# Key folding of the first attention with high and low weights stacked in 128 rows

**Trace summary.** One profiled execution on the slowest core, in us unless ns is written; L12 is line 12 of the kernel. 1 busy time (PEld: TensorE's weight loads), 2 busy tenths in 40 slices (PEclk: granted clock), 3 DMA queues, 4 the chain that ended last, 5 costly groups with the idle time before them and its releaser, 6 DMA issues. The chain is left out here.

```text
span 1027.5 us, 14623 instructions
## 1 busy us (share of the span) xinstructions
PE 899.9 (88%) x4735; PEld 697.6 (68%) x4735; DVE 568.6 (55%) x1067; ACT 334.4 (33%) x604; POOL 422.9 (41%) x339
## 2 busy tenths in 40 slices
PE   4999997888599999999949968898389798999996
PEld 3899896886466666667738966777278654556654
DVE  5777887557344434443479877668767541222221
ACT  3343442321033333343334435344144321112211
POOL 4686784002368887774402230630350005022232
PEclk9999999897699999998969979899579899999998
DMA  8312110019535534656520010100000195122211
GB/s 307 118 54 79 43 43 1 1 39 397 212 63 88 82 75 79 151 75 153 183 82 1 1 37 1 37 1 1 11 1 1 53 427 191 52 42 41 40 29 11
DMA packets 38593, 84.81 MB, mean 83 GB/s; under 512 B 9741, under 2 KB 27533, under 8 KB 36014
## 3 DMA queue, kind: packets, MB, share of 16 engines
q1 hardware_dynamic: 22062, 64.56, 17.9%
q0 software_dynamic: 16176, 19.31, 11.4%
q10 hardware_dynamic: 288, 0.07, 0.0%
HBM read 71.23 MB, written 20.68 MB: 89 GB/s over the span
## 5 line engine op out<-in xcount | busy, mean ns | idle before, releaser
L2503 PE MATMUL ffn_GU<-ffn_W,ffn_XTB 128*128 x252 | 91.2, 485 | 1.3 <-DVE ffn_XTB L2411 0.7
L1808 POOL DMA_INDIRECT out_x<-ffn_YB,ffn_XB x23 | 35.8, 1557 | 120.6 <-DVE ffn_YB L1936 118.6
L1987 PE MATMUL ffn_GU<-ffn_W,ffn_XTB 128*128 x184 | 85.0, 605 | 0.1
L2213 POOL DMA_INDIRECT kept_MARKED<-scratch_rows,kept_IDX x63 | 62.5, 992 | 51.7 <-DMA scratch_rows<-ffn_WEIGHT 32.8
L2395 DVE TENSOR_TENSOR ffn_GB<-ffn_GU,ffn_BIAS 128x352 f32<-128x352 f32 x63 | 33.1, 525 | 87.5 <-PE ffn_GU L2503 79.7
L2503 PEld LDWEIGHTS ffn_GU<-ffn_W,ffn_XTB 128*128 128x128 f32 x252 | 43.7, 191 | 34.0 <-issue 19.8
L2534 PE MATMUL ffn_DN<-ffn_W,ffn_HT 96*128 x252 | 64.8, 379 | 0.0
L2014 PE MATMUL ffn_DN<-ffn_W,ffn_HT 128*128 (+1 forms) x248 | 58.8, 380 | 2.0 <-issue 1.2
L2251 ACT ACTIVATE ffn_HG<-ffn_GB 128x176 f32<-128x176 f32 x63 | 22.1, 350 | 117.1 <-DVE ffn_GB L2395 88.8
L1925 DVE COPY ffn_XTB<-ffn_XP 128x256 f32<-128x256 f32 x23 | 9.8, 425 | 89.7 <-PE ffn_XP L1996 89.7
L345 POOL TENSOR_TENSOR attn_RP<-attn_RP,attn_RS 128x512 f32<-128x512 f32 x32 | 40.8, 1295 | 44.3 <-DVE attn_RS L508 44.3
(11 more groups left out here) (505 smaller groups left out, 2478.3 us busy)
## 6 DMA issues: line engine op xcount, KB each, us to landing
ffn_W<-in_f_w SPq DMA_DIRECT2D x9, 1536.0 KB, 6.4
ffn_W<-in_f_w SPq DMA_DIRECT2D x16, 608.0 KB, 17.2
attn_W<-in_L_pairs SPq DMA_DIRECT2D x7, 1088.0 KB, 4.9
scratch_rows<-in_rows_empty SPq DMA_DIRECT2D x1, 2967.0 KB, 13.2
ffn_XB<-scratch_rows SPq DMA_DIRECT2D x23, 129.0 KB, 2.1
ffn_BIAS<-in_f_bias SPq DMA_DIRECT2D x1, 2816.0 KB, 16.8
kept_STAGE<-in_f_w SPq DMA_DIRECT2D x1, 2048.0 KB, 8.6
kept_STAGE<-in_L_pairs SPq DMA_DIRECT2D x2, 768.0 KB, 6.0
```

The source lines that it names most:

```text
L1808: pool.indirect_dma_start(out[:, :], bass.IndirectOffsetOnAxis(ap=XB[:, i % NB, D:D + 1].bitcast(I32), axis=0), YB[:, i % 3, :], None, bou ...
L1987: last = pe.matmul(GU[:, m, :], x, weights(e, k * 2 * HID3 + m * HID3, HID3), start=k == 0, stop=k == KD - 1)
L2213: pool.indirect_dma_start(XB[:, i % NB, :], None, DR["rows0"][:, :], bass.IndirectOffsetOnAxis(ap=IDX[:, i:i + 1], axis=0)).then_inc(rows_ ...
L2503: last = pe.matmul(GU[:, n % 2, 0:2 * HID], XTB[:, i % 2, k * P:(k + 1) * P], flat[:, bass.ds(e * WIDTH0 + k * 2 * HID, 2 * HID)], start=k ...
```

**Old kernel.**

- median of 3 runs: 1022.82 us (1022.66 to 1023.95)
- the profiled execution's own time: 1029.35 us
- its span in the profile: 1027.5 us
- mean granted TensorE clock: 0.923
- TensorE matmul busy (whole span): 899.9 us, 88%
- VectorE, ScalarE, GpSimd busy (whole span): 568.6 us, 334.4 us, 422.9 us
- 60 to 160 us: TensorE matmul, VectorE, ScalarE, GpSimd busy: 100.00, 79.36, 39.65, 73.83 us
- distance of two steps (VectorE's first product, 98.99 and 118.15 us): 19.16 us

**Computes.**

```python
q_hk = (hidden_q @ Wq.T).reshape(Bv, Sv, H, K)                  # 256 -> 16 heads x 128
q_big = _apply_rope(jnp.einsum('bshk,hkq->bshq', q_hk, w_kc_q), sin_q, cos_q)   # 192
kv_r = _apply_rope(kv_c, sin_k[None], cos_k[None])              # the context, 64 channels
q_r = jnp.einsum('bshq,hqr->bhsr', q_big, W_qr)
k_r = jnp.einsum('bld,hdr->bhlr', kv_r, W_kr)
scores = jnp.einsum('bhsr,bhlr->bhsl', q_r, k_r)
attn = jax.nn.softmax(scores, axis=-1)
ctx_c = jnp.einsum('bhsl,bld->bhsd', attn, kv_r)
ctx_lat = jnp.einsum('bhsd,hkd->bhsk', ctx_c, w_kc_kv)          # then @ Wo.T
```

**Modification.** G is one buffer in place of a high and a low one. W_kr of each head stands twice side by side in the host's layout, so that the folding gives the same 64 rows of G twice, for both heads in its columns. ScalarE writes all 128 rows as high part, and VectorE then overwrites rows 64 to 127 with the low part. The keys are made by two matmuls of 256 columns for each block: G against KV's high part (whose 128 rows hold the context twice), and G against KVZ, which holds KV's low part in rows 0 to 63 and zeros below. The three blocks' results stand in TR at once, and four ScalarE instructions of 32 rows place them into U, whose other places were cleared once.

```diff
-                G = split(ctx, "G", [P, 2 * CQ])
+                G = sbuf(ctx, "G", [P, 2 * CQ], F32R)
+                KVZ = sbuf(ctx, "KVZ", [P, B * L], F32R)
...
+                FOLDED = TR[:, :, :].rearrange("p a n -> p (a n)")[:, 0:3 * B * L]
+                u_cleared = sem(ctx, "u_cleared")
...
# gpsimd
+                        pool.memset(U[:, :, :, :].rearrange("p t b l -> p (t b l)"), 0.0).then_inc(u_cleared, 1)
...
+                            pool.wait_ge(kvb_cleared, 3)
                             rope.wait(pool)
-                            pool.wait_ge(kvb_cleared, 2)
+                            rope.inc(pool.tensor_copy(KVZ[0:64, :], KV[1][0:64, :].bitcast(F32)))
+                            rope.wait(pool)
...
# scalar
                         def key_value_weights(p):
-                            for k in range(2):
-                                src, dst = gy_slot(k, p, 0)
-                                act.wait_ge(gy_ps, 2 * p + k + 1)
-                                act.activation(dst, src, ACT.Copy).then_inc(gy_hi, 1)
-
-                        def keys(p, t):
-                            act.wait_ge(keys_ps, 3 * p + t + 1)
-                            act.activation(U[:, t, :, :].rearrange("p b l -> p (b l)"), TR[:, t % 2, :], ACT.Copy).then_inc(keys_out, 1)
+                            act.wait_ge(gy_ps, 2 * p + 1)
+                            act.activation(G[:, :], TR[:, 0, 0:2 * CQ], ACT.Copy).then_inc(gy_hi, 1)
+                            act.wait_ge(gy_ps, 2 * p + 2)
+                            act.activation(y_slot(p, 0), TR[:, 1, 0:D], ACT.Copy).then_inc(gy_hi, 1)
+
+                        def keys(p):
+                            act.wait_ge(keys_ps, p + 1)
+                            for q in range(4):
+                                rows, j = slice(32 * q, 32 * q + 32), q % 2
+                                act.activation(U[rows, :, :, L * j:L * j + L].rearrange("p t b l -> p (t b) l"),
+                                               FOLDED[rows, :].rearrange("p (n l) -> p n l", l=L), ACT.Copy).then_inc(keys_out, 1)
...
                             if not last:
                                 high(p + 1, 0)
-                            keys(p, 0)
-                            keys(p, 1)
+                            if age < 1:
+                                act.wait_ge(u_cleared, 1)
+                            keys(p)
                             if not last:
                                 high(p + 1, 1)
                                 high(p + 1, 2)
-                            keys(p, 2)
-                            if not last:
                                 query_weights(p + 1)
...
# vector
                         def key_value_weights(p):
...
+                            dve.wait_ge(gy_hi, 2 * p + 1)
+                            dve.tensor_tensor(G[64:P, :], TR[64:P, 0, 0:2 * CQ], G[64:P, :].bitcast(F32), ALU.subtract).then_inc(gy_lo, 1)
+                            dve.wait_ge(gy_hi, 2 * p + 2)
+                            dve.tensor_tensor(y_slot(p, 1), TR[:, 1, 0:D], y_slot(p, 0).bitcast(F32), ALU.subtract).then_inc(gy_lo, 1)
...
+                        dve.memset(KVZ[:, :].bitcast(F32), 0.0).then_inc(kvb_cleared, 1)
...
# tensor
-                        def keys(p, t, first=False):
-                            if first and t == 0:
-                                pe.wait_ge(kvb_ready, 4)
-                            if t == 0:
-                                pe.wait_ge(gy_lo, 2 * p + 2)
-                            if t == 2:
-                                pe.wait_ge(keys_out, 3 * p + 1)
-                            mm3(pe, TR[:, t % 2, :], both(lambda i: G[i][:, P * t:P * (t + 1)]), both(lambda i: KVB[i][:, :, :].rearrange("p b l -> p (b l)"))).then_inc(keys_ps, 1)
+                        def keys(p, first=False):
+                            if first:
+                                rope.wait(pe)
+                            pe.wait_ge(gy_lo, 2 * p + 2)
+                            for t in range(3):
+                                at, to = slice(P * t, P * (t + 1)), FOLDED[:, t * B * L:(t + 1) * B * L]
+                                pe.matmul(to, G[:, at], KV[0][:, :], start=True, stop=False)
+                                last = pe.matmul(to, G[:, at], KVZ[:, :], start=False, stop=True)
+                            last.then_inc(keys_ps, 1)
...
# score and score_rest wait for keys_out 4 * p + 4, turn for 4 * p + 12
...
                             query(p, 1, age < 1)
-                            keys(p, 0, age < 1)
-                            keys(p, 1)
+                            keys(p, age < 1)
                             query(p, 2)
-                            keys(p, 2)
...
# pairs, the host's layout
-        w[p, rows, O_KR + DC * j:O_KR + DC * (j + 1)] = W_kr[h].T
+        w[p, rows, O_KR:O_QR] = np.tile(W_kr[h].T, (1, 2))
```

More of the change, by code:

```diff
@@ L301, in made, with y_slot @@
                     return QB[:, 2 + h, 0:KD * CQ].rearrange("p (c i) -> p c i", i=32)
-                def gy_slot(k, p, part):
-                    return (TR[:, 0, 0:2 * CQ], G[part][:, :]) if k == 0 else (TR[:, 1, 0:D], Y[part][:, bass.ds(p * D, D)])
+                def y_slot(p, part):
+                    return Y[part][:, bass.ds(p * D, D)]
                 def steps(eng, step):
@@ L631, in key_value_weights @@
                             last.then_inc(gy_ps, 1)
-                        def keys(p, t, first=False):
-                            if first and t == 0:
-                                pe.wait_ge(kvb_ready, 4)
-                            if t == 0:
-                                pe.wait_ge(gy_lo, 2 * p + 2)
-                            if t == 2:
-                                pe.wait_ge(keys_out, 3 * p + 1)
-                            mm3(pe, TR[:, t % 2, :], both(lambda i: G[i][:, P * t:P * (t + 1)]), both(lambda i: KVB[i][:, :, :].rearrange("p b l -> p (b l)"))).then_inc(keys_ps, 1)
+                        def keys(p, first=False):
[7 more added lines that the diff above has]
+                            last.then_inc(keys_ps, 1)
                         def score(p, g, first=False):
                             pe.wait_ge(rope_add, ADDS * p + 2 * (g + 1))
-                            pe.wait_ge(keys_out, 3 * p + 2)
+                            pe.wait_ge(keys_out, 4 * p + 4)
                             if not first:
@@ L656, in score_rest @@
                             pe.wait_ge(rope_add, ADDS * p + ADDS)
-                            pe.wait_ge(keys_out, 3 * p + 3)
+                            pe.wait_ge(keys_out, 4 * p + 4)
                             for g in range(2):
@@ L666, in turn @@
                             if keys_behind:
-                                pe.wait_ge(keys_out, 3 * p + 9)
+                                pe.wait_ge(keys_out, 4 * p + 12)
                             else:
```

**Outcome.** Change in run time: -1.1%.

| | before | after |
|---|---|---|
| median | 1023.38 us (1022.66 to 1025.49, 4 runs) | 1011.83 us (1008.13 to 1013.30, 4 runs) |
| ratio of the times | | 0.9888, 95% interval 0.9865 to 0.9911 |
| the profiled execution, its span | 1029.35, 1027.5 us | 1013.30, 1011.5 us |
| mean granted TensorE clock | 0.923 | 0.924 |
| TensorE matmul busy | 899.9 us | 887.4 us |

A forecast was written before the change was run, and what follows sets the result against it. The prediction took TensorE as the bound of the first attention's repeated step. Its terms, 7 x 1.35 + 0.7 - 0.8 = 9.35 us, came off 1022.8 us to give 1013.4 us, range 1011.2 to 1017.0 us.

The forecast's parts named there:

- TensorE's term: Key matmuls in each repeated step of the first attention: from 2.07 us to 0.72 us, taking 1.35 us off TensorE.
- The evictions, called beside the path: Four ScalarE key evictions of 384 elements, at most 2.4 us together, ending about 4 us before the first score matmul.
- VectorE's sine product, said to "just fit": Second sine product ends at 107.65 us, just before the next query weights load at about 107.73 us after the change.
- The 0.1 us a step allowed for a hold-up: Allowance for query weights waiting on VectorE's second sine product in the first attention: 0.8 us in all.
- The last step, 0.7 us: Last step of the first attention: only the third key block's move ahead of the last query counts, some 0.7 us.
- What was counted as nothing: Clearing U and KVZ and the extra copy fall in start-up idle time or well before the first keys: no cost.
- The later stages, said to follow unchanged: Stages after the first attention should run unchanged, only shifted earlier.
- The way to a slower kernel, a lost clock: TensorE, held up at semaphores, runs one step at 1.2 GHz: some 18 us more, 1031 us; slower by over 0.2%: 0.03.

**Why the prediction was right, and where a term of it was off.**

**The main cause.** The change takes 1.38 us of TensorE's time off each repeated step of the first attention (19.16 to 17.78 us), in a stage where TensorE is busy without a gap (80.00 of 80 us) at the full clock. With TensorE's time put back (18 key matmuls of 256 columns in place of 6, all else as changed) the step was 19.21 us again and the kernel took 1023.0 us. Over the eight pairs of heads, from the first key matmul to the output stage's first matmul ("the stretch"), the gain came to 9.7 us (156.9 to 147.2 us). The measured totals fell by 11.55 us in the first comparison and by 9.4 and 9.2 us in two more. The prediction had 9.35 us and a time of 1013.4 us; the three medians, 1011.83, 1012.94 and 1011.49 us, lie inside its range of 1011.2 to 1017.0 us, near the lower end.

**TensorE's term, 1.35 us a step.** The prediction took nine 512-column matmuls at 0.23 us against six of 256 columns at 0.12 us. Measured: 1.38 us. The step follows the streamed columns from eighteen narrow matmuls down to the changed kernel's six, with everything else of the change left in place or left out. Below six it does not: three matmuls fewer bring 0.11 us and not 0.36 us.

| key matmuls in a step | step us | stretch us |
|---|---|---|
| 9 of 512 (before) | 19.16 | 156.9 |
| 18 of 256 in the changed kernel | 19.21 | 158.4 |
| 6 of 512 in the kernel before | 18.46 | 151.5 |
| 9 of 256 in the changed kernel | 18.14 | 149.9 |
| 6 of 256 (changed kernel) | 17.78 | 147.2 |
| 3 of 256 in the changed kernel | 17.67 | 145.7 |

The version with 6 of 512 leaves out the product with G's low part, that with 3 of 256 the product with the context's low part. With 18 narrow matmuls the changed kernel took as long as the kernel before; so neither the order of the blocks nor the evictions' new form makes any of the gain. How the gain divides between fewer passes and narrower ones depends on what is taken first: two wide passes in place of three bring 0.70 us, and halving their width then 0.68 us; three narrow passes in place of three wide ones bring 1.02 us, and dropping one of them then 0.36 us. The Trainium skill ("TensorE: Matmul & The Clock Gate", section "Back-to-back issue gap") gives an isolated spacing of the columns divided by 2.4, plus 2.5 ns. By that figure, an estimate, 256 and 512 columns would be spaced 0.11 and 0.22 us; the traces show 0.12 and 0.23 us, slightly more. For streams with a weight load ahead of each matmul, as here, the same section gives about 131 ns at 512 columns; the traces do not agree with that.

**The evictions, called beside the path.** This held, but by luck, for their time and their room were both mis-sized. The prediction counted 384 elements in each of the four new evictions, at most 2.4 us together, ending about 4 us ahead of the scores. They have 768 elements and take 0.80 us each, 3.29 us together; they begin after the last key matmul and end 0.47 us before the scores' first weight load. One eviction more lengthened the step by 0.28 us and made TensorE wait 0.19 us; four more made the kernel 2.4% slower than before. One slip was arithmetic: a shape of 3 x 4 x 64 was not multiplied out. It does not explain the 4 us: with the predicted 2.4 us the evictions would have ended at 100.14 + 2.4 = 102.54 us, only 1.4 us ahead of that weight load (103.90 us). So something else in the 4 us was wrong as well; the prediction gives no times for it. With the room taken for 4 us, nothing in it would have warned of a kernel in which TensorE waits. Moving only the third key block's two matmuls behind the last query block, which starts the evictions 2.7 us later, made the kernel slower than before (1035.87 us). The Trainium skill ("ScalarE: Activation LUTs", section "What ACT_TABLE_LOAD costs") states, for an instruction with immediate scale and bias, 186 ns plus 0.833 ns for each element of a row. For 768 elements that is an estimate of 0.83 us; the trace agrees, with 0.80 us.

**VectorE's sine product, said to "just fit".** The prediction had the next query weights load just after VectorE's second sine product. It did fit: in the changed kernel they load 0.08 us after the product ends and TensorE does not wait. With 0.36 us less of TensorE's work they load 0.06 us after it and do wait (0.36 us), so the room was some 0.02 us. The 0.1 us a step allowed for a hold-up did not come in the later steps (1.38 us gained). It came in the first two, where the steps shrank by 1.05 and 1.08 us only. TensorE's weight loads wait there 0.34 us and 0.29 us for GpSimd and 0.16 us for VectorE; these are not the hold-up that the prediction had in mind. By the predicted terms the gain without hold-ups was 7 x 1.35 + 0.7 = 10.15 us; 9.7 us came, so 0.45 us was lost where 0.8 us had been allowed. The allowance was made for another hold-up than the one that came, so that the sum came so near is in part luck.

**The last step, 0.7 us.** The prediction counted less for this step, as no further query weights follow in it. From VectorE's low part of G in the last step to the output stage it was 27.2 us before (159.2 to 186.4) and 26.5 us after (149.8 to 176.3): 0.7 us.

**What was counted as nothing.** The clearing of U and KVZ and the extra copy left no mark: the first key matmul began at 29.1, 30.3 and 30.9 us in three runs of the changed kernel and at 29.5 and 30.1 us in two of the kernel before, and what it waited for was VectorE's low part of Y (0.39 us), not the copy.

**The later stages, said to follow unchanged.** They do, within their own spread. From the output stage's first matmul to the end the traces give 841.1 and 834.5 us for the kernel before, and 835.2, 833.5 and 830.0 us for the changed one. The output stage's first matmuls run at the granted clock of 0.50 in both kernels, until 189.1 us before (2.7 us) and until about 181 us after (4.7 us); that stage's second group of matmuls therefore starts 7.1 us after the first before and 7.9 us after the change. But it was 7.4 us in a second run of the kernel before, and 8.5 and 7.0 us in two more of the changed one, so these 0.8 us are not the change's. The two first profiles differ by 16.0 us in their spans, far more than the stage gained, and 7.2 us of them lie in the last layer: its first 64 expert matmuls took 52.2 us in that one execution of the kernel before, and 45.0 us in a second profile of it as in the changed kernel.

**The way to a slower kernel, a lost clock.** In the changed kernel it did not happen: the granted clock is 1.00 from 60 to 140 us, and also from 30 to 60 us; no matmul waits in either, and the longest wait of a weight load is 0.34 us. The mechanism is real, though. With four more evictions TensorE waited 2.72 us ahead of the scores in the middle steps, its granted clock was 0.73 and 0.59 over the score matmuls of two of them, and 32 score matmuls took 5.47 and 6.79 us instead of 3.76 us. In the first two steps waits of 2.59 and 2.68 us did not lower it. The Trainium skill ("TensorE: Matmul & The Clock Gate", section "What's actually happening") says that idleness brings the engine back from 2.4 to 1.2 GHz; the traces agree, with the reserve that not every such wait was followed by the lower clock. The prediction spoke of a few semaphores and did not say which; the one that the runs made costly was that of the evictions, 0.47 us away, which it had put at 4 us. Its price, a whole step at the lower clock (18 us), was seen nowhere: in one step the fall cost up to 3.0 us.

**What stays open.** The first comparison's 11.55 us exceed the 9.7 us of the stage. Its interval (9.1 to 13.8 us by the ratio) holds the smaller figure, and the two repeats gave 9.2 and 9.4 us, so I take the excess for spread; no run shows its cause. The loss of the first two steps (0.3 us each) is not split into its waits either.

**What to carry to other kernels.**

Where TensorE is busy without a gap, count streamed columns: zero blocks in a block-diagonal operand and separate passes for a low part are columns too, and each 256 of them cost 0.12 us here. Before counting the gain, multiply out the shape of each new eviction and lay its end beside the instruction that waits for it; 32 rows of 768 elements cost 0.80 us on ScalarE, while 128 rows of 512 cost 0.60 us, so splitting by rows saved nothing here. And when other engines finish only 0.1 and 0.5 us ahead of what the bounding engine asks of them, as here, the next saving on the same engine gives little: 0.36 us less of TensorE's time brought 0.11 us a step.

**What the runs showed of the hardware that was not expected.**

- A wait can have two prices. In the run with four more evictions, some 2.7 us of waiting cost nothing further in each of the first two steps (32 score matmuls in 3.81 us), and a further 1.4 to 3.0 us in each of the next five (5.23 to 6.79 us), where the matmuls behind it ran partly at the lower clock. With waits of 2.0 to 2.1 us they took 3.81 or 3.84 us in four steps and 5.43 or 5.44 us in three.
- ScalarE's time follows the width of a row, and 32 rows are no cheaper than 128: 0.49 us for 128 x 384, 0.60 us for 128 x 512 and 1.02 us for 128 x 1024; 32 x 768 took 0.80 us, and halfway between the times for widths of 512 and 1024 lies 0.81 us.
- The program's start is not repeatable to the microsecond: the first key matmul of one and the same kernel began at 29.1, 30.3 and 30.9 us. The stretch from there to the output stage repeated to 0.1 us, while the totals of one kernel spread by 0.6% (1008.13 to 1013.69 us, changed) and more.
